# Layer 2's grouped attention: weighed values of two units in one step on TensorE, and bias and least value in one VectorE instruction per head

## The chip, the cores and the metric

One core of one Trainium2 chip runs the whole program once. The metric is device time in microseconds; a time given for a kernel is the median of several runs. A profile is one further execution, taken by the hardware profiler.

## The reference

The reference is a decoder of four layers, each with a self-attention, a cross-attention and a feed-forward part, on x of 8 x 128 x 128. The change is in the third layer's self-attention ("layer 2", counted from 0). It gets the normed x (8 batches of 128 tokens, 128 wide):

```python
qkv = inputs @ W_qkv
q = qkv[..., :Q_DIM].reshape(B, S, NUM_Q_HEADS, HEAD_DIM).transpose(0, 2, 1, 3)     # 32 heads of 64
k = qkv[..., Q_DIM:Q_DIM + KV_DIM].reshape(B, S, NUM_HEADS, HEAD_DIM).transpose(0, 2, 1, 3)   # 16 heads
v = qkv[..., Q_DIM + KV_DIM:].reshape(B, S, NUM_HEADS, HEAD_DIM).transpose(0, 2, 1, 3)
k = jnp.repeat(k, NUM_QUERIES, axis=1)
v = jnp.repeat(v, NUM_QUERIES, axis=1)
rel = (pos[None, :] - pos[:, None]).astype(jnp.float32)
bias = ALIBI_SLOPES[:, None, None] * rel[None, :, :]
scores = jnp.einsum('bhqd,bhkd->bhqk', q, k) / math.sqrt(HEAD_DIM) + bias[None]
scores = jnp.where(causal[None, None], scores, -jnp.inf)
attn = jax.nn.softmax(scores, axis=-1)
out = jnp.einsum('bhqk,bhkd->bhqd', attn, v)
```

The heads' results are put side by side and multiplied with an output matrix, and the product is added to x. All is float32.

## The kernel before, in words

Each engine runs its own list of instructions in order, written out by hand, stage after stage; they wait for each other on counting semaphores (`g["scored"](n)` is a wait until n units are scored). In this stage the batches go in two halves of four. The 16 key heads go in 4 groups of 4 (2 pairs of key heads, hence 8 query heads). A unit is one batch, one key head of each of the group's two pairs, and the two query heads of each: four heads' scores of 128 x 128 in one PSUM bank of 128 x 512. A half has 32 units (`UNITS`), 8 to a group (`GU`); units k and k+1 with k even form a pair that differs in the key head alone.

A unit passes through these works. The loop over `step` puts them in every engine's list, each work some steps behind the first:

- S, TensorE, L2445, at even steps, for units k = step and step + 1 at once: the scores, by matmuls on the two row halves of the array (64 x 128), into banks 0 and 1. It waits until the previous pair's banks are read (`masked`).
- VectorE, `scores_dve`, L2523 and L2527, at step k: one SCALAR_TENSOR_TENSOR takes minus one eighth of the scores less the bias, 128 x 512, from the bank into a tile in SBUF (`masked`); one TENSOR_REDUCE over that tile gives each head's least value per row (`lowest`).
- ScalarE, L2499, at step k: four exponentials of 128 x 128, with the sums.
- VectorE, L2564, at step k + 1: the reciprocal of the sums. GpSimd, L2509: times it.
- T, TensorE, L2427, at step k + 3: four turns (transposes). ScalarE, L2490, at the same step: copies the turned bank into one of three SBUF tiles (`probs`).
- V, TensorE, L2416, at step k + 4: the weighed values, matmuls on the two column halves of the array (128 x 64), into bank 5 or 6. VectorE, L2554, at the same step: copies them out (`oT`).
- O, TensorE, L2402, at step k + 5: the output projection, summed up in bank 7.
- P, TensorE, L2364 or L2368, at each step of the first three groups: one of the 8 parts of the next group's projection (`project_part`), all through bank 4. ScalarE (even parts) and VectorE (odd parts) copy it out, in `project_part_out`, L378.

TensorE's list in an even step is O, V, T, S, P, in an odd one O, V, T, P. ScalarE's in each step: the copy of L2490, the copy-out of P, the exponentials. VectorE's: the copy-out of V, L2523, L2527, the copy-out of P, the reciprocal. After a half's last step VectorE copies bank 7 into x (L2566). Some works of the stages before and behind are put in between at certain steps (`layer2_cross_ahead_pe` and others).

`masked_peaks_dve` (L586) is a helper that other stages use already: one TENSOR_TENSOR_REDUCE for each of four heads. It adds a mask to the scores, scales, writes the tile, and leaves the least or largest value of each row.
Of the kernel before, what the change touches and what calls it, by code (L numbers as in the profile page):

```python
# [11 lines left out]
ALU = mybir.AluOpType  # L12
# [19 lines left out]
KC = 4  # L32
QH, KVH, DH = 32, 16, 64
NPAIR = KVH // 2
FF = 512
FI = 256
MIN_F, MAX_F = 3, 10
# [102 lines left out]
def build_program(nc, d, out):  # L140
    with ExitStack() as ctx:
# [2132 lines left out]

        def layer1_experts_pool(pool):
            second_rows_pool(pool, e1, 0)
            pool.iota(rel, pattern=[[1, P]], base=0, channel_multiplier=-1,
                      allow_small_or_imprecise_dtypes=True).then_inc(*pool_step.next())
            pool.wait_ge(*pool_step.now())
            pool.tensor_tensor(rel, rel, causal[:, :], ALU.add).then_inc(rel_ready.sem, 1)  # L2280
            rows_and_results_pool(pool, e1, "L2_attn")

        def layer1_experts_dve(dve):
# [29 lines left out]
        b2_wq, b2_wk, b2_wv = w_qkv[:, 0:2048], w_qkv[:, 2048:3072], w_qkv[:, 3072:4096]  # L2313
        b2m = Moved(signal, "AV" * 32)
        b2g = {n: signal(n, total) for n, total in (
            ("scored", 2 * UNITS), ("masked", 2 * UNITS), ("lowest", 2 * UNITS), ("exped", 2 * UNITS),
            ("inverse", 2 * UNITS), ("over_sum", 2 * UNITS), ("probs_turned", 2 * UNITS), ("probs", 2 * UNITS),
            ("valued", 2 * UNITS), ("oT", 2 * UNITS), ("projected", 2 * UNITS))}
        FIRST_BANKS = ((6, 2, 3, 0, 4, 5, 6, 2), (4, 6, 5, 2, 3, 4, 6, 5))
# [28 lines left out]
        def layer2_attention_pe(pe):  # L2348
# [23 lines left out]
            for i in range(2):  # L2372
                U0 = UNITS * i
                if i:
                    pe.wait_ge(*xs["L2_attn"](1))
                    pe.wait_ge(*norm["L2_attn"]["xn1"](1))
                pe.matmul(banks[7][:, :], ident[:, :], x_half(i), start=True, stop=False)
                for part in range(8):
                    if i:
                        if part == 0:  # L2380
                            pe.wait_ge(*m.out(32 * i - 1))
                        if part == 1:
                            pe.wait_ge(*g["oT"](U0))
                        if part == 4:
                            pe.wait_ge(*g["probs"](U0))
                    project_part(i, 0, part)
                if i == 0:
                    pe.wait_ge(*m.out(last_first(0, 0)))
                for step in range(UNITS + 5):
                    if i == 0 and step == LATE + 1:  # L2390

                        pe.wait_ge(*m.out(31))
                        turn_x_pe(pe, "L2_attn", 1, 4)
                    if i == 1:
                        layer2_cross_ahead_pe(pe, step)
                    k = step - 5
                    if k >= 0:
                        u, r, gg = k // 2 % PER, k % 2, k // GU
                        pe.wait_ge(*g["oT"](U0 + k + 1))
                        for j in range(2):  # L2400
                            c = (2 * (2 * gg + j) + r) * P
                            o = pe.matmul(banks[7][:, u * P:(u + 1) * P], b2["oT"][k % 2][:, j * P:(j + 1) * P],  # L2402
                                          b2_wo[:, c:c + P], start=False, stop=k == UNITS - 1 and j == 1)
                        o.then_inc(g["projected"].sem, 1)
                    k = step - 4
                    if 0 <= k < UNITS:

                        gg, u, r = k // GU, k // 2 % PER, k % 2
                        pe.wait_ge(*g["probs"](U0 + k + 1))
                        pe.wait_ge(*(g["oT"](U0 + k - 1) if k >= 2 else m.out(last_first(i, 5 + k))))  # L2410
                        if k % GU == 0:
                            pe.wait_ge(*m.out(32 * i + 8 * gg + 6))
                            pe.wait_ge(*m.out(32 * i + 8 * gg + 7))
                        for j in range(2):
                            for t in range(2):
                                o = pe.matmul(banks[5 + k % 2][64 * t:64 * t + 64, j * P:(j + 1) * P],  # L2416
                                              b2["v"][gg % 2][:, 4 * u + 2 * j + r, :],
                                              b2["p"][(U0 + k) % 3][:, (2 * j + t) * P:(2 * j + t + 1) * P], start=True,
                                              stop=True)
                        o.then_inc(g["valued"].sem, 1)  # L2420
                    k = step - 3
                    if 0 <= k < UNITS:

                        pe.wait_ge(*g["over_sum"](U0 + k + 1))
                        pe.wait_ge(*(g["probs"](U0 + k - 1) if k >= 2 else m.out(last_first(i, 2 + k))))
                        for j in range(4):
                            o = pe.transpose(banks[2 + k % 2][:, j * P:(j + 1) * P],  # L2427
                                             b2["a"][(U0 + k) % 6][:, j * P:(j + 1) * P], ident[:, :])
                        o.then_inc(g["probs_turned"].sem, 1)
                    k = step  # L2430
                    if k >= UNITS:
                        continue
                    gg, u, r = k // GU, k // 2 % PER, k % 2
                    if r == 0:
                        if k % GU == 0:
                            pe.wait_ge(*m.out(32 * i + 8 * gg + 4))
                            pe.wait_ge(*m.out(32 * i + 8 * gg + 5))
                        if U0 + k >= 2:
                            pe.wait_ge(*g["masked"](U0 + k))
                        for jj in range(2):  # L2440
                            for s in range(2):
                                for rr in range(2):
                                    at = (2 * jj + s) * P
                                    p, c = slice(64 * rr, 64 * rr + 64), slice(u * P, (u + 1) * P)
                                    o = pe.matmul(banks[rr][:, at:at + P], b2["qT"][gg % 2][p, 2 * jj + s, c],  # L2445
                                                  b2["kT"][gg % 2][p, jj, c], start=True, stop=True)
                                    if jj == 1 and s == 1:
                                        o.then_inc(g["scored"].sem, 1)
                    if gg + 1 < GROUPS:
                        project_part(i, gg + 1, k % GU)  # L2450

# [19 lines left out]
        def layer2_attention_act(act):  # L2471
            g = b2g
            for i in range(2):
                U0 = UNITS * i
                for part in range(8):
                    project_part_out(act, "A", i, 0, part)
                for step in range(UNITS + 5):
                    if i == 0 and step == 3:

                        act.wait_ge(*e1["returned"][1](16 * TILES))  # L2480
# [34 lines left out]
        def scores_dve(dve, i, k):  # L2515

            g = b2g
            gg, r, n = k // GU, k % 2, UNITS * i + k
            tile, h0 = b2["a"][n % 6], 4 * (2 * gg + r)
            dve.wait_ge(*g["scored"](n + 1))  # L2520
            if n >= 6:
                dve.wait_ge(*g["probs_turned"](n - 5))
            dve.scalar_tensor_tensor(tile, banks[r][:, :], -1.0 / np.sqrt(DH).item(),  # L2523
                                     bias[:, h0:h0 + 4, :].rearrange("p h t -> p (h t)"), ALU.mult,
                                     ALU.subtract).then_inc(g["masked"].sem, 1)
            dve.wait_ge(*g["masked"](n + 1))
            dve.tensor_reduce(b2["mn"][n % 8], tile.rearrange("p (j t) -> p j t", t=P), AX.X,  # L2527
                              ALU.min).then_inc(g["lowest"].sem, 1)
            if gg + 1 < GROUPS:
                project_part_out(dve, "V", i, gg + 1, k % GU)  # L2530

        def layer2_attention_dve(dve):
            g = b2g
            dve.wait_ge(*biases(8))
            for i in range(2):
                U0 = UNITS * i
                for part in range(8):
                    project_part_out(dve, "V", i, 0, part)
                for step in range(UNITS + 5):

                    if i == 0 and step in (8, 9):
                        add_two_dve(dve, e1, 1, step - 8)
# [3 lines left out]
                        centre_dve(dve, "L2_attn", 1)  # L2546
                    if i == 1:
                        layer2_cross_ahead_dve(dve, step)
                    k = step - 4
                    if 0 <= k < UNITS:  # L2550
                        dve.wait_ge(*g["valued"](U0 + k + 1))
                        if U0 + k >= 2:
                            dve.wait_ge(*g["projected"](U0 + k - 1))
                        dve.tensor_copy(b2["oT"][k % 2], banks[5 + k % 2][:, 0:2 * P]).then_inc(g["oT"].sem, 1)  # L2554
# [52 lines left out]
        def layer2_cross_ahead_pe(pe, step):  # L2607
            if step == UNITS + 1:
                pe.wait_ge(*weights("L2_xattn"))
                pe.wait_ge(*b2g["masked"](2 * UNITS))  # L2610
                turn_x_pe(pe, "L2_xattn", 0, 0)
                project_tokens_half_pe(pe, c2m, 1, W["L2_xattn_Wv"][:, :], ctxT, 0)
                project_tokens_half_pe(pe, c2m, 4, W["L2_xattn_Wv"][:, :], ctxT, 1)
# [1051 lines left out]
```

## Time and profile before

| | |
|---|---|
| median of 3 runs | 1161.05 us (1158.6 to 1166.68) |
| profiled execution | 1152.89 us, span from the first to the last instruction 1151.2 us |
| granted TensorE clock, mean over the span | 0.910 |
| busy, share of the span | TensorE 79%, VectorE 61%, ScalarE 52%, GpSimd 40% |
| this stage | first scores at 591.5 us, last copy into x at 813.4 us |

Times in the rows are microseconds from the span's start. A row of a timeline has start, duration, engine (PE TensorE, PEld its weight loads, DVE VectorE, ACT ScalarE, POOL GpSimd), line, operation, output<-inputs and shape, and the number of instructions merged into the row. A square bracket tells how long the engine stood idle ahead of it and what ended that. Matmuls are pipelined, and their ends are modelled; so the distance from start to start is what one of them costs, and its duration runs into the next one's.

### The profile page before, as it was taken

To read this page: it belongs to the slowest core of one execution; us is meant where nothing else is said; L and a number is where in the kernel's file an instruction comes from. 1 tells how busy PE (TensorE), PEld (TensorE's weight loads), DVE (VectorE), ACT (ScalarE), POOL (GpSimd) and SP (SyncE) were. 2 spreads that over 40 slices of the span, in tenths; PEclk is the share of its full clock that TensorE was granted. 3 is DMA by queue.
4 is the path that set the end of the run, shared out by engine and by line. 5 is a ranking of instruction groups with operands and counts; after the bars stand their busy time and mean duration, and the time that the engine had idled before them with its cause. 6 is when DMAs were issued, how large, how long until landed. Compare 5 with 4: busy or idle time off the path is not lost. (4 is left out here: it accounts for less than half of the span.)

```text
span 1151.2 us, 22384 instructions
## 1 busy us (share of the span) xinstructions
PE 906.7 (79%) x7744; PEld 667.2 (58%) x7744; DVE 701.0 (61%) x2404; ACT 598.3 (52%) x1670; POOL 455.9 (40%) x563
## 2 busy tenths in 40 slices
PE   5448887785699887848989988998878994287697
PEld 3315555453696456638957765676437883144587
DVE  4677885664336665552348765665677666777543
ACT  1128885572356756734657774776203222366244
POOL 3189883783453134535533331333321003111244
PEclk9769998996799988958999999999989998598789
DMA  8990000004374200053710000000303000000072
GB/s 260 145 136 3 2 1 20 2 2 127 99 233 175 88 2 2 20 157 110 240 33 2 1 1 2 2 1 1 124 1 147 1 1 19 0 1 1 20 220 93
DMA packets 75856, 71.85 MB, mean 62 GB/s; under 512 B 23752, under 2 KB 62528, under 8 KB 74432
## 3 DMA queue, kind: packets, MB, share of 16 engines
q1 hardware_dynamic: 71712, 61.84, 20.5%
q0 software_dynamic: 4032, 8.57, 2.0%
q8 instruction: 63, 1.03, 0.4%
q14 instruction: 49, 0.40, 0.1%
HBM read 54.93 MB, written 15.98 MB: 62 GB/s over the span
## 5 line engine op out<-in xcount | busy, mean ns | idle before, releaser
L2509 POOL TENSOR_TENSOR arena<-arena 128x512 f32<-128x512 f32 x64 | 66.6, 1041 | 151.6 <-DVE arena L2564 151.6
L2499 ACT ACTIVATE arena<-arena 128x128 f32<-128x128 f32 x256 | 99.2, 390 | 21.4 <-DVE arena L2527 21.2
L324 POOL TENSOR_TENSOR norm_rstd<-norm_std,minus_half 128x4 f32<-128x4 f32 x24 | 25.6, 1065 | 192.4 <-DVE norm_std L319 192.2
L1489 ACT ACTIVATE arena<-bank,w_L_ffn_b1T 128x128 f32<-128x128 f32 x192 | 54.8, 368 | 59.9 <-PE bank L1478 59.9
L1375 POOL DMA_INDIRECT results_two<-arena,places x60 | 58.4, 973 | 57.9 <-DVE arena L1370 54.2
L2523 DVE SCALAR_TENSOR_TENSOR arena<-bank,bufA 128x512 f32<-128x512 f32 x64 | 43.8, 684 | 30.6 <-PE bank L2445 30.6
L551 PE MATMUL bank<-arena 128*128 128x512 f32 x64 | 35.7, 645 | 22.6 <-DVE arena L511 18.8
L2828 ACT ACTIVATE arena<-bank 128x512 f32<-128x512 f32 x36 | 21.5, 598 | 60.0 <-PE bank L1197 59.9
L1009 ACT ACTIVATE arena<-bank 128x512 f32<-128x512 f32 x64 | 36.4, 598 | 28.0 <-PE bank L985 27.5
L2364 PE MATMUL bank<-xnT,w_qkv 128*128 128x512 f32 x96 | 49.7, 617 | 1.6 <-ACT arena L378 1.6
L2416 PE MATMUL bank<-arena 128*64 128x128 f32 x512 | 42.1, 285 | 10.5 <-ACT arena L2490 10.3
L378 ACT ACTIVATE arena<-bank 128x512 f32<-128x512 f32 x36 | 21.5, 596 | 54.4 <-PE bank L2364 35.4
L2402 PEld LDWEIGHTS bank<-arena 128*128 128x128 f32 x256 | 36.6, 191 | 21.9 <-issue 12.6
L1500 PE MATMUL bank<-bufB,arena 128*128 128x128 f32 x368 | 48.7, 276 | 0.3 <-ACT arena L1489 0.3
L2499 ACT ACTIVATION_READ_ACCUMULATOR arena<-arena 128x1 f32 x256 | 48.4, 189 | 0.0
L1370 DVE TENSOR_TENSOR arena<-bank,arena 128x128 f32<-128x128 f32 x40 | 11.6, 291 | 56.3 <-PE bank L1500 54.8
L2554 DVE COPY arena<-bank 128x256 f32<-128x256 f32 x64 | 26.8, 419 | 30.5 <-PE bank L2416 29.6
L2527 DVE TENSOR_REDUCE arena<-arena 128x4 f32<-128x512 f32 x64 | 43.9, 686 | 2.2
L1500 PEld LDWEIGHTS bank<-bufB,arena 128*128 128x128 f32 x368 | 44.9, 192 | 0.5 <-ACT arena L1489 0.5
L2402 PE MATMUL bank<-arena 128*128 128x128 f32 x256 | 41.2, 284 | 2.5 <-DVE arena L2554 1.9
L2427 PE MATMUL bank<-ident,arena 128*128 128x128 f32 x256 | 42.0, 287 | 1.0 <-POOL arena L2509 1.0
L378 ACT ACTIVATE xnT<-bank 128x512 f32<-128x512 f32 x21 | 12.5, 595 | 57.4 <-PE bank L338 57.4
(524 smaller groups left out, 2721.6 us busy)
## 6 DMA issues: line engine op xcount, KB each, us to landing
bufB<-in_L_ffn_w SPq DMA_DIRECT2D x28, 256.0 KB
bufA<-in_L_ffn_w SPq DMA_DIRECT2D x2, 2048.0 KB, 9.8
bufB<-in_L_ffn_W SPq DMA_DIRECT2D x2, 2048.0 KB, 11.3
arena<-in_L_ffn_W SPq DMA_DIRECT2D x16, 256.0 KB
bufB<-in_L_ffn_w SPq DMA_DIRECT2D x2, 2048.0 KB, 11.8
rows_two<-blank SPq DMA_DIRECT2D x4, 960.0 KB, 14.2
bufA<-in_L_ffn_W SPq DMA_DIRECT2D x12, 256.0 KB
arena<-in_L_ffn_w SPq DMA_DIRECT2D x12, 256.0 KB
```

What stands on the lines that cost most here:

```text
L1009: act.activation(m["p"][n % 4], banks[4 + n % 2][:, :], ACT.Copy).then_inc(s["probs"].sem, 1)
L1375: pool.indirect_dma_start(e["results_d"][h], bass.IndirectOffsetOnAxis(ap=places[:, h, i:i + 1], axis=0), e["out"][n % 24], None).then_inc ...
L1489: o = act.activation(e["hidden"][n % 3][:, f, :], banks[2 + n % 3][:, f * P:(f + 1) * P], ACT.Gelu, bias=b1[:, f:f + 1])
L1500: o = pe.matmul(result, e["hidden"][n % 3][:, f, :], w[:, f * P:(f + 1) * P], start=f == 0, stop=f == FF // P - 1)
L2364: o = pe.matmul(bank[:, :], w[:, c * P:(c + 1) * P], xnT[:, i * BANK:(i + 1) * BANK], start=True, stop=True)
L2402: o = pe.matmul(banks[7][:, u * P:(u + 1) * P], b2["oT"][k % 2][:, j * P:(j + 1) * P], b2_wo[:, c:c + P], start=False, stop=k == UNITS - 1 ...
L2416: o = pe.matmul(banks[5 + k % 2][64 * t:64 * t + 64, j * P:(j + 1) * P], b2["v"][gg % 2][:, 4 * u + 2 * j + r, :], b2["p"][(U0 + k) % 3][: ...
L2427: o = pe.transpose(banks[2 + k % 2][:, j * P:(j + 1) * P], b2["a"][(U0 + k) % 6][:, j * P:(j + 1) * P], ident[:, :])
L2499: o = act.activation(tile, tile, ACT.Exp, bias=b2["mn"][n % 8][:, j:j + 1], scale=-1.0, accum_out=b2["sm"][n % 8][:, j:j + 1])
L2509: pool.tensor_tensor(tile, tile, bc(b2["rs"][n % 4], 2, P), ALU.mult).then_inc(g["over_sum"].sem, 1)
L2523: dve.scalar_tensor_tensor(tile, banks[r][:, :], -1.0 / np.sqrt(DH).item(), bias[:, h0:h0 + 4, :].rearrange("p h t -> p (h t)"), ALU.mult, ...
L2527: dve.tensor_reduce(b2["mn"][n % 8], tile.rearrange("p (j t) -> p j t", t=P), AX.X, ALU.min).then_inc(g["lowest"].sem, 1)
```

## The change

TensorE's list gets another order: in even steps V of two units (step - 5 and step - 4), S, T, P; in odd steps O of two units (step - 6 and step - 5), T, P. VectorE copies out the two units' values at the even steps. There is one step more in each half. On VectorE the two instructions of a unit become four of `masked_peaks_dve`, one per head, which leave the least value at once; S then waits for `lowest`, as `masked` is gone. The helper adds the bias ahead of the scale, so `rel` is written 8 times as large. The loop on GpSimd is the same, as is the order of ScalarE's work.

```diff
-            pool.iota(rel, pattern=[[1, P]], base=0, channel_multiplier=-1,
+            pool.iota(rel, pattern=[[int(ROOT_DH), P]], base=0, channel_multiplier=-int(ROOT_DH),
...
-                for step in range(UNITS + 5):
+                for step in range(UNITS + 6):
...
-                    k = step - 5
-                    if k >= 0:
+                    for k in ((step - 6, step - 5) if step % 2 else ()):
+                        if not 0 <= k < UNITS:
+                            continue
                         u, r, gg = k // 2 % PER, k % 2, k // GU
                         pe.wait_ge(*g["oT"](U0 + k + 1))
...
-                    k = step - 4
-                    if 0 <= k < UNITS:
-
+                    for k in (() if step % 2 else (step - 5, step - 4)):
+                        if not 0 <= k < UNITS:
+                            continue
                         gg, u, r = k // GU, k // 2 % PER, k % 2
                         pe.wait_ge(*g["probs"](U0 + k + 1))
...
-                    k = step - 3
-                    if 0 <= k < UNITS:
-
-                        pe.wait_ge(*g["over_sum"](U0 + k + 1))
-                        pe.wait_ge(*(g["probs"](U0 + k - 1) if k >= 2 else m.out(last_first(i, 2 + k))))
-                        for j in range(4):
-                            o = pe.transpose(banks[2 + k % 2][:, j * P:(j + 1) * P],
-                                             b2["a"][(U0 + k) % 6][:, j * P:(j + 1) * P], ident[:, :])
-                        o.then_inc(g["probs_turned"].sem, 1)
                     k = step
-                    if k >= UNITS:
-                        continue
-                    gg, u, r = k // GU, k // 2 % PER, k % 2
-                    if r == 0:
+                    if k < UNITS and k % 2 == 0:
+                        gg, u = k // GU, k // 2 % PER
...
-                            pe.wait_ge(*g["masked"](U0 + k))
+                            pe.wait_ge(*g["lowest"](U0 + k))
...
+                    k = step - 3
+                    if 0 <= k < UNITS:
+
+                        pe.wait_ge(*g["over_sum"](U0 + k + 1))
+                        pe.wait_ge(*(g["probs"](U0 + k - 1) if k >= 2 else m.out(last_first(i, 2 + k))))
+                        for j in range(4):
+                            o = pe.transpose(banks[2 + k % 2][:, j * P:(j + 1) * P],
+                                             b2["a"][(U0 + k) % 6][:, j * P:(j + 1) * P], ident[:, :])
+                        o.then_inc(g["probs_turned"].sem, 1)
+                    k, gg = step, step // GU
                     if gg + 1 < GROUPS:
                         project_part(i, gg + 1, k % GU)
...
-            dve.scalar_tensor_tensor(tile, banks[r][:, :], -1.0 / np.sqrt(DH).item(),
-                                     bias[:, h0:h0 + 4, :].rearrange("p h t -> p (h t)"), ALU.mult,
-                                     ALU.subtract).then_inc(g["masked"].sem, 1)
-            dve.wait_ge(*g["masked"](n + 1))
-            dve.tensor_reduce(b2["mn"][n % 8], tile.rearrange("p (j t) -> p j t", t=P), AX.X,
-                              ALU.min).then_inc(g["lowest"].sem, 1)
+            masked_peaks_dve(dve, tile, banks[r], lambda j: bias[:, h0 + j, :], -1.0 / ROOT_DH, ALU.min, b2["mn"][n % 8],
+                             g["lowest"])
...
-                    k = step - 4
-                    if 0 <= k < UNITS:
+                    for k in (() if step % 2 else (step - 5, step - 4)):
+                        if not 0 <= k < UNITS:
+                            continue
                         dve.wait_ge(*g["valued"](U0 + k + 1))
```

## Rows read from the trace of the kernel before

**Rows 1.** Busy us by stretch: A:B, length, engines (instructions), clock, DMA share, GB/s.

```profile
716.00:778.00 62.00, 60.84 (x512) 44.76 (x508) 42.60 (x92) 45.28 (x182) 20.72 (x20) 1.00 0.01 1
778.00:803.00 25.00, 20.47 (x205) 15.54 (x205) 15.61 (x36) 17.74 (x78) 9.36 (x9) 1.00 0.00 1
```

The engines stand in the order PE, PEld, DVE, ACT, POOL.

**Rows 2.** The same view for line L2490 alone: ScalarE's busy us (instructions), clock, DMA.

```profile
726.00:751.00 25.00, 4.61 (x8) 1.00 0.01 2
778.00:802.00 24.00, 4.60 (x8) 1.00 0.00 1
```

**Rows 3.** Timeline of TensorE, one pair of units with projections (second half).

```profile
742.81 1.13 PE L2364 MATMUL bank<-xnT,w_qkv 128*128 128x512 f32 x2
743.77 0.61 PE L2402 MATMUL bank<-arena 128*128 128x128 f32 x4
744.31 0.66 PE L2416 MATMUL bank<-arena 128*64 128x128 f32 x8
744.90 0.66 PE L2427 MATMUL bank<-ident,arena 128*128 128x128 f32 x4
745.39 1.02 PE L2364 MATMUL bank<-xnT,w_qkv 128*128 128x512 f32 x2
746.25 0.61 PE L2402 MATMUL bank<-arena 128*128 128x128 f32 x4
746.79 0.66 PE L2416 MATMUL bank<-arena 128*64 128x128 f32 x8
747.38 0.66 PE L2427 MATMUL bank<-ident,arena 128*128 128x128 f32 x4
747.96 1.16 PE L2445 MATMUL bank<-arena 64*128 64x128 f32 x16
749.05 0.48 PE L2368 MATMUL bank<-w_qkv,xnT 128*128 128x256 f32 x1
```

**Rows 4.** Timeline of ScalarE in the same pair.

```profile
743.97 0.60 ACT L378 ACTIVATE arena<-bank 128x512 f32<-128x512 f32 x1 [1.30 <-PE bank L2364]
744.46 0.39 ACT L2499 ACTIVATE arena<-arena 128x128 f32<-128x128 f32 x1
...
746.00 0.58 ACT L2490 ACTIVATE arena<-bank 128x512 f32<-128x512 f32 x1
```

**Rows 5.** Timeline of all engines, a pair of units without projections (second half).

```profile
795.40 0.57 ACT L2490 ACTIVATE arena<-bank 128x512 f32<-128x512 f32 x1
...
795.87 0.39 ACT L2499 ACTIVATE arena<-arena 128x128 f32<-128x128 f32 x1
796.02 0.66 PE L2416 MATMUL bank<-arena 128*64 128x128 f32 x8 [1.05 <-ACT arena L2490]
...
796.61 0.66 PE L2427 MATMUL bank<-ident,arena 128*128 128x128 f32 x4
...
796.73 0.42 DVE L2554 COPY arena<-bank 128x256 f32<-128x256 f32 x1 [1.03 <-PE bank L2416]
...
797.20 1.16 PE L2445 MATMUL bank<-arena 64*128 64x128 f32 x16
...
798.39 0.69 DVE L2523 SCALAR_TENSOR_TENSOR arena<-bank,bufA 128x512 f32<-128x512 f32 x1 [1.24 <-PE bank L2445]
...
799.84 0.40 ACT L2499 ACTIVATE arena<-arena 128x128 f32<-128x128 f32 x1 [1.85 <-DVE arena L2527]
...
801.39 0.57 ACT L2490 ACTIVATE arena<-bank 128x512 f32<-128x512 f32 x1
```

**Rows 6.** Timeline of VectorE in another stage: the helper's instruction, first and last of four.

```profile
158.72 0.28 DVE L591 CUSTOM_DVE_ANT_0 arena<-bank,window 128x128 f32<-128x128 f32 x1
...
159.34 0.29 DVE L591 CUSTOM_DVE_ANT_0 arena<-bank,window 128x128 f32<-128x128 f32 x1
```

**Rows 7.** Timeline of TensorE in another stage: 8-row matmuls, then 32-column ones.

```profile
450.71 0.51 PE L1985 MATMUL bank<-bufA,arena 8*128 8x128 f32 x12
451.16 0.32 PE L2001 MATMUL bank<-arena 128*32 128x128 f32 x4
```

More of the change, by code:

```diff
@@ L34 @@
 NPAIR = KVH // 2
+ROOT_DH = 8.0
 FF = 512
@@ L2315, in build_program @@
         b2g = {n: signal(n, total) for n, total in (
-            ("scored", 2 * UNITS), ("masked", 2 * UNITS), ("lowest", 2 * UNITS), ("exped", 2 * UNITS),
+            ("scored", 2 * UNITS), ("lowest", 2 * UNITS), ("exped", 2 * UNITS),
             ("inverse", 2 * UNITS), ("over_sum", 2 * UNITS), ("probs_turned", 2 * UNITS), ("probs", 2 * UNITS),
@@ L2476, in layer2_attention_act @@
                     project_part_out(act, "A", i, 0, part)
-                for step in range(UNITS + 5):
+                for step in range(UNITS + 6):
                     if i == 0 and step == 3:
@@ L2538, in layer2_attention_dve @@
                     project_part_out(dve, "V", i, 0, part)
-                for step in range(UNITS + 5):
+                for step in range(UNITS + 6):
                     if i == 0 and step in (8, 9):
@@ L2609, in layer2_cross_ahead_pe @@
                 pe.wait_ge(*weights("L2_xattn"))
-                pe.wait_ge(*b2g["masked"](2 * UNITS))
+                pe.wait_ge(*b2g["lowest"](2 * UNITS))
                 turn_x_pe(pe, "L2_xattn", 0, 0)
```

## The prediction

> **What bounds the kernel now.** I read the busy time by stretch first. While a half still projects, TensorE is busy 60.84 of 62 us and ScalarE, VectorE and GpSimd much less; in a half's last group, which projects nothing, TensorE is busy 20.47 of 25 us, and no engine is full. The granted clock is 1.00 throughout (its upper level, 2.4 GHz), and the DMA share is 0.01 at most, so no transfer bounds this stage [rows 1]. Then the pace: ScalarE's copy of the turned weights (L2490) runs once a unit, and 8 fall into 25.0 us with projections and 8 into 24.0 us without: 6.25 and 6.0 us for a pair of units [rows 2].
>
> In the following, for unit k: S are the scores (of two units), T the four turns, V the weighed values, O the output projection, P one projection part of the next group.
>
> TensorE's timeline for one pair, start to start: P 0.96, O 0.54, V 0.59, T 0.49, P 0.86, O 0.54, V 0.59, T 0.58, S 1.09; sum 6.24, the whole pace: with projections TensorE's own queue is the bound [rows 3]. The same operation costs more beside one of another shape. T takes 0.49 ahead of P and 0.58 ahead of S, P 0.86 after T and 0.96 after S. So leaving a shape costs about 0.10, and entering full shape from the row halves of S 0.10. I read O as 0.44 plus 0.10 for leaving, T as 0.43 plus 0.06 for entering from the column halves of V, V as 0.44 plus 0.05 and 0.10. Six such changes a pair today.
>
> ScalarE runs beside that with little to spare. From its copy-out of P, 0.49 to the first exponential, 1.54 to the end of four, 0.58 for the copy of the weights [rows 4]; this copy releases V two steps later. Around that loop today: 0.49 + 1.54 + 0.58 + 0.05 (copy to V) + V 0.59 + T 0.58 + S 1.09 + 1.16 (P's start to its copy-out, 742.81 to 743.97) = 6.08 [rows 3 to 5]. That is 0.17 under TensorE's 6.25, so it is the next bound.
>
> Without projections the loop is the bound, and its rows add up: copy's end to V 0.05, V to T 0.59, T to S 0.59, S to VectorE's first instruction 1.19, two VectorE instructions 1.45, exponentials 1.55, copy 0.57: 5.99, the measured pace [rows 5].
>
> **The change, part by part.** (1) TensorE's order. An even step becomes V, V, S, T, P, an odd one O, O, T, P. Three changes of shape a pair remain: into V, from V straight to S, out of S. By the figures above: V pair 0.59 + 0.44 = 1.03; S 1.09; T after S 0.43 + 0.11 = 0.54; P 0.86; O, O 0.88; T 0.43; P 0.86 + 0.10 = 0.96. Sum 5.79, against 6.25. The direct change from V's column halves to S's row halves is not in this stage. The nearest row is 8-row matmuls followed by 32-column ones: the second starts 0.06 before the modelled end of the first (450.71 + 0.51 against 451.16), as T does after V (744.31 + 0.66 against 744.90: 0.07) [rows 3, 7]. Bounds: 0.1 less (no cost) and 0.5 more (a whole unit's V exposed); I take the ordinary price.
>
> (2) With TensorE at 5.79, ScalarE's loop decides. The loop no longer holds T ahead of S, since T now follows, and V's odd partner is ready earlier and runs ahead of the wait. So: 0.49 + 1.54 + 0.58 + 0.05, then V to S 0.44 + 0.10 = 0.54, S 1.09, T 0.54, P to its copy-out 1.16 - 0.11 = 1.05. Sum 5.88. The gain is 6.25 - 5.88 = 0.37, not the 0.46 that TensorE saves. This holds for pairs whose values and scores run beside projections: even steps 4 to 22, 10 intervals in each half, 20 in all: 7.4 us. Bounds: 0.46 (TensorE's own sum) and 0 (the loop a little longer than composed).
>
> (3) Without projections (even steps 24 to 30: 4 intervals a half, 8 in all) S starts at 0.05 + 0.54 = 0.59 after the copy's end, VectorE at 1.78.
>
> The new VectorE instruction runs elsewhere in this kernel, from a bank with a mask, 128x128, four in a row: first to last start 0.62, the last 0.29 long, so 0.91 for a unit. With 0.05 to the release, as from the copy to V, that is 0.96 against today's 1.45, and the exponentials could start at 2.74 [rows 5, 6].
>
> Here another wait is later: ScalarE must first copy the unit before, whose T now stands behind S. T starts at 0.59 + 1.09 = 1.68, takes 0.66 and 0.05 to the release, the copy starts at 2.39, and the exponentials follow 0.47 behind it (795.40 to 795.87): 2.86. Then 1.55 + 0.57 gives 4.98, against 5.99: 1.01 each, 8.1 us. So 0.12 of VectorE's saving is wasted. Bounds: 0.64 (only T taken out of the loop, with VectorE as slow as today) and 1.13 (T's place free).
>
> The Trainium skill bears on this instruction: its page "VectorE: DVE Perf Modes", section "The DRAIN you can't avoid", says that the next operation doesn't start until the pipeline has emptied, which speaks against four short instructions in the place of two long ones. The rows show four starts 0.21 apart (0.62 over three) at 0.28 to 0.29 each, so each starts before the one ahead of it has ended [rows 6]; they decide. By the rule a unit would take 4 x 0.285 = 1.14, the exponentials start at 2.97, and the whole gain be 0.9 us less.
>
> (4) What costs nothing. VectorE's saving while projecting is hidden behind the loops of (2). S now waits for the least value instead of the masked scores: S to VectorE 1.19, two units of 0.91 and a reciprocal of about 0.2 end 3.2 us after S starts, and the next S comes 4.98 or 5.88 after it. Queued behind S are T and P, and ScalarE waits for both; so if that slack of 1.7 us went, the loop would grow by the rest. O of the later unit waits for its copy-out, V 0.66 + 0.05 + copy 0.42 after V's start [rows 5]; S and T stand between and cover it. O then has T behind it, needed by ScalarE's next copy at 2.86 + 1.55 = 4.41 without projections; it is through at 0.05 + 0.54 + 1.09 + 0.54 + 0.88 + 0.71 = 3.81. The distances scaled by 8 are set up once, by the same instructions.
>
> (5) Starts and ends of the halves. Each has one step more. In the first half's end T no longer waits behind V, which may save one round of T 0.66 and copy 0.57; in the second half's end the query projection of the next stage stands ahead of the last V instead of covering its copy-out, which may cost 0.66 + 0.05 + 0.42. I take 0 for both together, bounds -1.3 and +1.3. At the starts a shorter VectorE leg may save 0.5 each; I take 0.
>
> **Sum.** 7.4 + 8.1 = 15.5 us off the profiled execution's 1152.89 us (span 1151.2): 1137.4, or 1.34% less. The median of the three runs, 1161.05, lies 0.7% above that execution; the same share off it gives 1145.4 us.
>
> **Rivals.** *Half of it.* With projections the pace stays at 6.25: the loop of (2) was at 6.08, so 0.17 of waits that I don't see, on each of 20 intervals, would leave TensorE idle where it now saves. For it: two bounds lie within 0.2 us of each other. Against: the same way of adding gave 5.99 without projections, to the hundredth. Then 8.1 us are left: 1152.9.
>
> *Slower: the straight change from column halves to row halves.* Its price comes once a pair, between V and S, in the loop in both stretches. Each 0.1 us takes 2.8 us over 28 intervals; from 0.55 us extra the kernel is slower than before, and at 1 us by 12 us: 1173. For it: the pair of shapes has no row in this stage. Against: the nearest row shows no extra at all [rows 7].
>
> *Given back behind the stage,* by a wait that is not bound to it: then 1161. Against: no transfer is under way here [rows 1], and the next stage starts from x, which this one writes last.
>
> That V doesn't stand side by side is part of the first: in the last group the odd unit's V goes before the wait and TensorE idles between the two; this costs nothing, as counted in (3).
>
> **Chances.** Forecast 0.66, half of it 0.20, given back 0.09, slower 0.05. The forecast's own range, with the bounds of (2), (3) and (5): 1139 to 1150. To hold 8 in 10 I add the half case and the scatter of the runs before (2.5 us below and 5.6 above their median): 1137 to 1156. About 1%, 11.6 us, is what a measurement of this kernel can tell from no change. The forecast lies beyond it by 4 us, nearly all its chance: faster 0.65; the half case, what is given back and the rest: 0.30; slower 0.05.
>
> **What would show it.** In the stretch with projections 8 copies (L2490's line) should take 23.5 us instead of 25.0, in the last group 19.9 instead of 24.0. TensorE should wait about 0.1 us a pair before the second V with projections, and S start 0.54 after that V. After S, T first, then its copy, then the exponentials without a gap: a gap there means VectorE is the later one. The four VectorE instructions should start 0.21 apart. I am wrong if the first matmul of S comes more than 0.3 us after the last of V, if the pace with projections stays over 6.1, or if the stage gets 15 us shorter and the whole doesn't.

## The result, and the profile after

The changed kernel takes 1146.5 us in the median of four runs, the kernel before 1161.2: a ratio of 0.985, with the interval 0.981 to 0.989. The forecast was 1145.4 us.

The profiled execution took 1145.82 us (span 1144.1). That is only 7.1 us under the one of before, 1152.89. The stage itself, from its first scores to the start of its last copy into x, went from 221.9 us (591.5 to 813.4) to 206.1 (596.5 to 802.5): 15.8 us less, where 15.5 were forecast. All the rest, the same instructions in both, took 929.2 us in the profile of before and 938.0 in that of after. A stage 15 us shorter in a whole that isn't was a sign of being wrong in the prediction, and these two profiles look half like it; the medians, 14.7 us apart, don't. The section on the experiments shows that the rest scatters about as much without the change.

The pace, from the windows on line L2491 (ScalarE's copy of the turned weights, L2490 before; columns as in [rows 2]):

```profile
733.00:756.60 23.60, 4.69 (x8) 1.00 0.01 2
770.50:790.60 20.10, 4.70 (x8) 1.00 0.01 2
```

Eight copies in 23.6 us and in 20.1: 5.90 and 5.03 us a pair, where [rows 2] had 6.25 and 6.0. The forecast was 5.88 and 4.98. The busy time by stretch (columns as in [rows 1]):

```profile
714.00:772.00 58.00, 57.07 (x519) 42.33 (x518) 32.73 (x197) 46.51 (x189) 20.95 (x21) 1.00 0.01 2
772.00:790.00 18.00, 15.27 (x169) 12.76 (x168) 10.26 (x79) 14.72 (x64) 7.28 (x7) 1.00 0.01 2
```

VectorE is busy 56% of the first stretch, after 69% in [rows 1]; the granted clock is still 1.00. TensorE looks as full as before, 57.07 of 58 us, but its modelled ends hide short waits. The next two views show one. TensorE's timeline for a pair with projections, against [rows 3]:

```profile
734.29 1.24 PE L2418 MATMUL bank<-arena 128*64 128x128 f32 x16
735.46 1.16 PE L2436 MATMUL bank<-arena 64*128 64x128 f32 x16
736.55 0.66 PE L2446 MATMUL bank<-ident,arena 128*128 128x128 f32 x4
737.04 1.02 PE L2365 MATMUL bank<-xnT,w_qkv 128*128 128x512 f32 x2
737.90 1.05 PE L2404 MATMUL bank<-arena 128*128 128x128 f32 x8
738.79 0.60 PE L2446 MATMUL bank<-ident,arena 128*128 128x128 f32 x4
739.23 1.02 PE L2365 MATMUL bank<-xnT,w_qkv 128*128 128x512 f32 x2
740.18 0.55 PE L2418 MATMUL bank<-arena 128*64 128x128 f32 x6
```

Start to start: V pair 1.17, S 1.09, T 0.49, P 0.86, O pair 0.89, T 0.44, P 0.95; sum 5.89. The V pair costs 0.14 more than its 1.03. S follows V straight, and its start lies 0.07 ahead of V's modelled end (734.29 + 1.24 against 735.46), as at the other changes of shape here and in [rows 3] (0.07 to 0.08). ScalarE in the same pair, against [rows 4]:

```profile
737.24 0.60 ACT L2491 ACTIVATE arena<-bank 128x512 f32<-128x512 f32 x1 [0.89 <-PE bank L2446]
738.10 0.60 ACT L379 ACTIVATE arena<-bank 128x512 f32<-128x512 f32 x1 [0.26 <-PE bank L2365]
738.60 0.39 ACT L2500 ACTIVATE arena<-arena 128x128 f32<-128x128 f32 x1
...
740.13 0.58 ACT L2491 ACTIVATE arena<-bank 128x512 f32<-128x512 f32 x1
```

ScalarE waits for P (0.26 ahead of the copy-out) and then does the copy-out, the exponentials and the copy, which ends at 740.71. V of the next pair's first unit has started at 740.18, and its last matmul at 740.56; at their pitch of 0.11 the second unit's V could start at 740.67. It starts at 740.77, right behind the end of the copy. Its weight loads name that copy as what they waited for:

```profile
740.76 0.42 PEld L2418 LDWEIGHTS bank<-arena 128*64 128x64 f32 x8 [0.17 <-ACT arena L2491]
```

So ScalarE's loop holds TensorE. The copy-out to the exponentials 0.50, to the copy 1.53, the copy 0.58 and its release 0.05, then the second V to S 0.59, S 1.09, T 0.49 and P to its copy-out 1.06 make 5.89.

A pair without projections, all engines, against [rows 5]:

```profile
774.66 0.57 ACT L2491 ACTIVATE arena<-bank 128x512 f32<-128x512 f32 x1
...
775.29 0.66 PE L2418 MATMUL bank<-arena 128*64 128x128 f32 x8 [0.78 <-ACT arena L2491]
...
775.87 1.16 PE L2436 MATMUL bank<-arena 64*128 64x128 f32 x16
...
776.97 0.66 PE L2446 MATMUL bank<-ident,arena 128*128 128x128 f32 x4
777.07 0.29 DVE L592 CUSTOM_DVE_ANT_0 arena<-bank,bufA 128x128 f32<-128x128 f32 x1 [0.65 <-PE bank L2436]
...
777.66 0.60 ACT L2491 ACTIVATE arena<-bank 128x512 f32<-128x512 f32 x1 [0.89 <-PE bank L2446]
...
777.71 0.29 DVE L592 CUSTOM_DVE_ANT_0 arena<-bank,bufA 128x128 f32<-128x128 f32 x1
...
778.15 0.39 ACT L2500 ACTIVATE arena<-arena 128x128 f32<-128x128 f32 x1
...
779.69 0.58 ACT L2491 ACTIVATE arena<-bank 128x512 f32<-128x512 f32 x1
```

Four instructions of VectorE go from 777.07 to 778.00. The exponentials start at 778.15 all the same, 0.49 behind the start of the copy at 777.66, without a gap: the copy is the later one, and it waited for T, which now stands behind S. That is the wait forecast in the place of VectorE's.

The four instructions start 0.21 apart (777.07 and 777.71 are the first and the last), at 0.29 each: each starts before the one ahead of it has ended, as in [rows 6]. The rule that the prediction weighed is from the Trainium skill's page "VectorE: DVE Perf Modes", section "The DRAIN you can't avoid": the next operation doesn't start until the pipeline has emptied. The same paragraph adds that a next operation that is not held starts earlier, which the prediction left out; the 0.21 measured here agree with that, and the 1.14 a unit of the rule without the addition didn't come.

The end of the second half, TensorE and VectorE:

```profile
800.62 0.66 PE L2418 MATMUL bank<-arena 128*64 128x128 f32 x8
801.32 0.42 DVE L2552 COPY arena<-bank 128x256 f32<-128x256 f32 x1 [3.12 <-PE bank L2418]
801.80 0.71 PE L2404 MATMUL bank<-arena 128*128 128x128 f32 x4 [0.53 <-DVE arena L2552]
802.55 0.69 DVE L2564 COPY x<-bank 128x512 f32<-128x512 f32 x1 [0.81 <-PE bank L2404]
```

TensorE stands idle for 0.53 us between the last V and the last O, since the query projection has already run.

### The profile page after: what moved, and what is told of

It is laid out like the page before. It is cut to its first block and busy times, and to the rows that moved or that the text cites. A ratio compares the mean times of both kernels' runs of the same rounds, so it can differ in the third digit from the quotient of the medians.

```text
span 1144.1 us, 22768 instructions
## 1 busy us (share of the span) xinstructions
PE 901.5 (79%) x7744; PEld 669.3 (58%) x7744; DVE 672.4 (59%) x2788; ACT 599.0 (52%) x1670; POOL 455.9 (40%) x563
## 3 DMA queue, kind: packets, MB, share of 16 engines
q8 instruction: 63, 1.03, 0.4%
## 5 line engine op out<-in xcount | busy, mean ns | idle before, releaser
L2510 POOL TENSOR_TENSOR arena<-arena 128x512 f32<-128x512 f32 x64 | 66.6, 1041 | 135.0 <-DVE arena L2562 135.0
L592 DVE CUSTOM_DVE_ANT_0 arena<-bank,bufA 128x128 f32<-128x128 f32 x256 | 58.1, 284 | 16.2 <-PE bank L2436 16.0
L2826 ACT ACTIVATE arena<-bank 128x512 f32<-128x512 f32 x36 | 21.6, 599 | 63.0 <-PE bank L1198 63.0
L379 DVE COPY arena<-bank 128x512 f32<-128x512 f32 x36 | 24.9, 691 | 48.6 <-PE bank L2365 34.3
L2491 ACT ACTIVATE arena<-bank 128x512 f32<-128x512 f32 x64 | 37.6, 587 | 29.3 <-PE bank L2446 29.3
L1010 ACT ACTIVATE arena<-bank 128x512 f32<-128x512 f32 x64 | 36.5, 599 | 26.6 <-PE bank L986 26.1
L1371 DVE TENSOR_TENSOR arena<-bank,arena 128x128 f32<-128x128 f32 x40 | 11.6, 291 | 57.8 <-PE bank L1501 56.3
L2418 PEld LDWEIGHTS bank<-arena 128*64 128x64 f32 x512 | 26.6, 136 | 31.4 <-ACT arena L2491 16.3
L2093 POOL TENSOR_TENSOR arena<-arena 128x512 f32<-128x512 f32 x32 | 32.4, 1040 | 26.4 <-DVE arena L592 26.4
L592 DVE DVE_READ_ACCUMULATOR2_ANT arena<- 128x1 f32 x512 | 42.3, 83 | 0.0
L784 ACT ACTIVATE arena<-arena 128x512 f32<-128x512 f32 x32 | 20.2, 632 | 42.1 <-POOL arena L806 41.7
```

Source lines behind the costliest of these rows:

```text
L379: return eng.activation(dst, src, ACT.Copy) if who == "A" else eng.tensor_copy(dst, src)
L592: o = dve.tensor_tensor_reduce(tile[:, c], scores[:, c], masks(j), scale, start, ALU.add, op, mx[:, j:j + 1])
L1010: act.activation(m["p"][n % 4], banks[4 + n % 2][:, :], ACT.Copy).then_inc(s["probs"].sem, 1)
L2491: act.activation(b2["p"][(U0 + k) % 3], banks[2 + k % 2][:, :], ACT.Copy).then_inc(g["probs"].sem, 1)
L2510: pool.tensor_tensor(tile, tile, bc(b2["rs"][n % 4], 2, P), ALU.mult).then_inc(g["over_sum"].sem, 1)
```

## Experiments

The theory is that of the prediction: with projections TensorE's queue and ScalarE's loop lie close together, and the longer one decides; without projections the loop over V, S, VectorE or T, and ScalarE decides. "P pair" is the time of a pair with projections, "last pair" that of one in a half's last group, both from the timeline (start of S to the next start of S, in those pairs of the second half that no other work disturbs). "Stage" runs from the first scores to the start of the last copy into x. "Rest" is the span less the stage. Ratios are to the kernel before on the same chip.

| kernel | P pair | last pair | stage | rest | ratio (interval) |
|---|---|---|---|---|---|
| before | 6.25 | 6.00 | 221.9 | 929.2 | |
| before, again | 6.25 | 6.00 | 222.0 | 937.7 | |
| changed | 5.90 | 5.03 | 206.1 | 938.0 | 0.985 (0.981 to 0.989) |
| e1, VectorE alone | 6.25 | 5.52 | 216.9 | 936.6 | 0.997 (0.994 to 1.000) |
| e2, order alone | 5.90 | 5.41 | 210.3 | 936.0 | 0.992 (0.989 to 0.995) |
| e3, T ahead of S | 6.09 | 5.52 | 213.7 | 934.8 | 0.992 (0.988 to 0.995) |
| e4, T first | 5.80 | 5.00 | 203.0 | 931.0 | 0.983 (0.978 to 0.988) |
| e5, copy-outs swapped | 5.76 | 5.03 | 201.1 | 930.5 | 0.984 (0.979 to 0.989) |
| e6, single units | 6.05 | 5.04 | 209.7 | 939.7 | 0.990 (0.984 to 0.996) |
| e7, e4 and reciprocal first | 5.80 | 4.93 | 202.7 | 939.1 | 0.986 (0.982 to 0.990) |
| e10, together | 5.76 | 4.93 | 200.3 | 940.7 | 0.978 (0.973 to 0.983) |
| e11, query behind V | 5.90 | 5.03 | 205.5 | 932.6 | |

**The two halves of the change, each alone.** e1 puts the VectorE part on the kernel before:

```diff
-            dve.scalar_tensor_tensor(tile, banks[r][:, :], -1.0 / np.sqrt(DH).item(), ...
-            dve.tensor_reduce(b2["mn"][n % 8], ...
...
+            masked_peaks_dve(dve, tile, banks[r], lambda j: bias[:, h0 + j, :], -1.0 / ROOT_DH, ALU.min, ...
```

> The kernel before with the VectorE change alone (four instructions per unit in place of two), TensorE's order as before. Theory of two loops: with projections TensorE's own queue decides, so the pair stays at 6.25 us; without them the loop gets 0.05 + 0.59 + 0.59 + 1.19 + 0.96 + 1.55 + 0.57 = 5.50 instead of 5.99. Gain 8 x 0.49 = 3.9 us, about 0.3%. Rival (VectorE's work decides in both stretches): the pair with projections gets shorter too, to about 5.8, and the gain is over 12 us.

Measured: 6.25 and 5.52. VectorE's saving does nothing where TensorE's queue decides, and shortens the loop of the last group. The stage got 5.1 us shorter rather than 3.9: two pairs in which VectorE also has other work gained too. One interval of S fell from 7.04 to 6.35 in the first half, beside additions of the stage before, and one from 7.75 to 7.18 in the second, beside the norm of the next stage.

e2 is the changed kernel with the two old instructions, hence TensorE's order alone.

> The changed kernel with the two old VectorE instructions, so the new order of TensorE alone. Theory of two loops: with projections 5.90 us a pair, as with the whole change; without them 0.05 + 0.54 + 1.19 + 1.45 + 1.55 + 0.57 = 5.35. Gain against the kernel before 20 x 0.35 + 8 x 0.64 = 12.1 us, about 1.0%. Rival (VectorE decides): with projections the pair stays over 6.1.

Measured: 5.90 and 5.41, the stage 11.6 us shorter; of the 0.06 above 5.35, 0.05 is V to S, 0.59 instead of 0.54. The rival is out: with the old VectorE work the P pair is the same 5.90. In the disturbed pairs of the first half 6.32 and 6.23 are left, where the whole change has 5.90. The two parts alone give 5.1 and 11.6, together 15.8: they overlap by 0.9, nearly all of it in the last group, where 0.48 and 0.59 a pair make 0.97 together.

**T's place against the number of changes of shape.** e3, TensorE's works in even steps (their order, not the code):

```text
-    V, V, S, T, P
+    V, V, T, S, P
```

> The changed kernel with the turns T put back ahead of the scores S in even steps (V, V, T, S, P): four changes of shape a pair instead of three, and T back in ScalarE's loop. Theory of two loops: with projections 0.49 + 1.54 + 0.58 + 0.05 + 0.54 + 0.58 + 1.09 + 1.16 = 6.03 us a pair against 5.90; without them 0.05 + 0.54 + 0.59 + 1.19 + 0.96 + 1.55 + 0.57 = 5.45 against 5.03. 20 x 0.13 + 8 x 0.42 = 6 us longer than the changed kernel. Rival (only the number of changes of shape counts, at 0.15 each): 6.05 with projections, and 5.03 unchanged without them, where TensorE has idle time.

Measured: 6.09 and 5.52, where V to T takes 0.59 and not the 0.54 of the sums. The last group decides between the two: TensorE has idle time there, and still the pair grows by 0.49, since T stands in the loop again. The rival's unchanged 5.03 is out.

**The pairing without T's place, and T's place without the pairing.** e6 keeps T behind S and VectorE's four instructions, but O and V run one unit in every step, as before:

```diff
-                    for k in (() if step % 2 else (step - 5, step - 4)):
...
+                    k = step - 4
...
```

> The changed kernel without the pairing: O and V of one unit in every step as before, but T behind S in even steps and the four VectorE instructions as in the changed kernel. Five changes of shape a pair. Theory of two loops: with projections TensorE's own queue decides: 0.54 + 0.59 + 1.09 + 0.54 + 0.86 + 0.54 + 0.59 + 0.49 + 0.86 = 6.10 us a pair against 5.90, so the pairing is worth 0.20 there; without projections ScalarE's loop is nearly that of the changed kernel, 5.03 to 5.08, so the pairing is worth nothing there. Rival (the pairing brings the gain in both stretches): 6.25 with projections and over 5.3 without.

Measured: 6.05 and 5.04. So putting two units side by side is worth 0.15 us a pair with projections (6.05 to 5.90; the sum had 0.20) and nothing in the last group. The other 0.20 with projections (6.25 to 6.05) comes from T's place behind S, which also saves one change of shape, since e1 shows no gain from VectorE there. In the last group the gain comes from T's place and from VectorE.

**Which loop holds 5.90.** e5 changes one string: VectorE copies out the even parts of the projection and ScalarE the odd ones. TensorE's order is that of the changed kernel.

```diff
-        b2m = Moved(signal, "AV" * 32)
+        b2m = Moved(signal, "VA" * 32)
```

> The changed kernel with the projection's copy-outs swapped: VectorE takes the even parts, ScalarE the odd ones, so P of an even step stands no longer between S and the exponentials in ScalarE's list. Order of TensorE as in the changed kernel. Theory of two loops: ScalarE's loop with projections loses its tie to P, and TensorE's own 5.79 us a pair shows instead of 5.90; nothing changes without projections (5.03). 20 x 0.11 = 2.2 us shorter than the changed kernel's stage. Rival (5.90 is TensorE's own queue): 5.90 stays.

Measured: 5.76 and 5.03. TensorE's timeline of e5 for one pair:

```profile
731.62 1.02 PE L2365 MATMUL bank<-xnT,w_qkv 128*128 128x512 f32 x2
732.57 1.09 PE L2418 MATMUL bank<-arena 128*64 128x128 f32 x16
733.59 1.16 PE L2436 MATMUL bank<-arena 64*128 64x128 f32 x16
734.69 0.66 PE L2446 MATMUL bank<-ident,arena 128*128 128x128 f32 x4
735.18 1.03 PE L2369 MATMUL bank<-w_qkv,xnT 128*128 128x256 f32 x4
736.05 1.05 PE L2404 MATMUL bank<-arena 128*128 128x128 f32 x8
736.94 0.60 PE L2446 MATMUL bank<-ident,arena 128*128 128x128 f32 x4
```

The V pair now takes 1.02 to S in the place of 1.17: the wait inside it is gone, and the same list of TensorE runs at 5.76. In the changed kernel ScalarE's loop held it, by 0.14 a pair. Here TensorE's own sum shows, 0.03 under the 5.79 of the forecast, mostly because T after S takes 0.49 and not 0.54. The stage got 5.0 us shorter and not 2.2, since the start of the halves gained, too: the first copy of the turned weights comes 7.8 us after the first scores instead of 9.3, in the second half 16.5 after the copy into x instead of 16.9, and the first pair of each half takes 5.03 instead of 5.90. Against that the pair in which the projections end takes 5.60 instead of 5.03.

**T first.** e4 takes T ahead of V in even steps: still three changes of shape, but T is neither in ScalarE's loop nor behind S (again the order of the works):

```text
-    V, V, S, T, P
+    T, V, V, S, P
```

> The changed kernel with the turns T first in even steps (T, V, V, S, P): three changes of shape a pair as in the changed kernel, but T neither in ScalarE's loop nor behind S. Theory of two loops: with projections ScalarE's loop falls to about 5.45 and TensorE's own queue decides at 5.79 us a pair against 5.90; without projections ScalarE's copy is no longer late and VectorE's leg decides: 0.05 + 0.54 + 1.19 + 0.96 + 1.55 + 0.57 = 4.86 against 5.03. 20 x 0.11 + 8 x 0.17 = 3.6 us shorter than the changed kernel. Rival (TensorE's queue decides already at 5.90, whatever ScalarE does): 5.90 and 5.03 unchanged.

Measured: 5.80 as the theory had it, but 5.00 in the last group and not 4.86. e4's timeline says why:

```profile
777.70 0.17 DVE L2562 RECIPROCAL arena<-arena 128x4 f32<-128x4 f32 x1
...
777.95 1.04 POOL L2510 TENSOR_TENSOR arena<-arena 128x512 f32<-128x512 f32 x1 [2.16 <-DVE arena L2562]
...
779.05 0.66 PE L2413 MATMUL bank<-ident,arena 128*128 128x128 f32 x4 [0.70 <-POOL arena L2510]
...
779.63 1.09 PE L2427 MATMUL bank<-arena 128*64 128x128 f32 x16
...
780.66 0.60 PE L2445 MATMUL bank<-arena 64*128 64x128 f32 x6
```

T, now first, waits 0.70 us for GpSimd, which waits for a reciprocal that VectorE does only behind the scores; V and S stand behind T. A wait that had lain in cover became the next one. e7 puts that reciprocal ahead of the scores at even steps:

```diff
...
+                    first = step >= 4 and step % 2 == 0
+                    if first:
+                        inverse(step - 1)
                     k = step
                     if k < UNITS:
                         scores_dve(dve, i, k)
+                    if not first:
+                        inverse(step - 1)
```

> The kernel with T first, and VectorE's reciprocal of the odd unit put ahead of the scores at even steps. In the kernel with T first, T waited 0.7 us a pair for GpSimd in the stretch without projections. Theory: the loop there went S 1.19, scores 0.85, reciprocal and on to GpSimd 0.25, GpSimd 1.04, on to T 0.06, T 0.58, V pair 1.03 = 5.00; with the reciprocal earlier GpSimd is early too, and the leg over ScalarE decides at 4.86. 8 x 0.14 = 1.1 us less; with projections 5.80 unchanged. Rival (another wait holds 5.00): 5.00 unchanged.

Measured: 5.80 and 4.93 (one of the last pairs, in the second half, takes 5.13; e10 has the like). The rival's 5.00 is out, but half of the 0.14 came. V, released late, takes 0.59 to S there, 0.05 more than composed, as in the changed kernel.

**The end of the second half.** e11 moves the next stage's query projection behind the last V.

> The changed kernel with the next stage's query projection put behind the last V instead of ahead of it, in the second half's last even step. Theory: the projection covers the last copy-out of V again, so the second half's end (from the copy of the turned weights of unit 28 to the copy into x) falls from 12.79 us to about 12.0, as before the change. Rival (the end is longer because of the additional step itself): 12.8 unchanged.

From the copy of unit 28's turned weights to the copy into x the changed kernel takes 12.8 us, the kernel before 12.0, e11 12.2. The projection's place made most of the 0.8.

**The rest of the kernel.** One more look at the kernel before:

> The kernel before once more, one look. Theory: the stage takes 221.9 us again from its first scores to its last copy into x, while the rest, the same code in all runs, lies anywhere between 929 and 938 us as in the other profiles. Rival (the change lengthens the stages around it): the rest is 929 us again, as in the first profile of before.

The stage repeats to 0.1 us. The rest was 937.7 this time, and lies between 929.2 and 940.7 over the twelve profiles, without order by kernel: both ends are met by kernels whose other stages are alike. The first profile of before fell on the low end, that of after near the high one; so two single executions showed half of the difference. Of the 8.5 us between the two profiles of the kernel before, 7.4 lie behind the stage (337.8 and 345.2 us), where the granted clock was 0.88 on the mean in the first and 0.84 in the second; why it was lower isn't shown. In the profile of the changed kernel 5.0 us more lie ahead of the stage, at the same mean clock of 0.89; where these come from stays open.

Nothing of the gain was given back behind the stage that the medians could show: over the nine kernels with an interval, the stages got 133.7 us shorter in all, and the medians 132.8.

**Together.** e10 joins the swapped copy-outs, T and the odd reciprocal ahead from step 24 on, and the query projection behind V.

> What the runs so far point to, on the changed kernel: the projection's copy-outs swapped (VectorE the even parts); T first and the odd reciprocal ahead of the scores from step 24 on only, where nothing is projected; the next stage's query projection behind the last V of the second half. Theory: 5.76 us a pair with projections, 4.93 without, and the second half's end 0.7 us shorter. The stage: 201.1 of the kernel with swapped copy-outs, less 8 x 0.10 and about 1: 199 us, against 206.1 of the changed kernel and 221.9 before; about 1.9% faster than before. Rival (the edits hinder each other, VectorE now being the fuller engine): over 5.9 with projections and no shorter than 201 us.

Measured: 5.76 and 4.93, the stage 200.3 us, 1137.8 us in the median against 1163.4 before: ratio 0.978 (0.973 to 0.983). Stage and median are the shortest here, though the interval of the ratio overlaps those of e4, e5 and e7. The expected 199 were not reached: the pair in which the order changes takes 5.95 in each half where e5 has 5.60, one later pair 5.14, and the first half's end is 0.4 longer than in e5.

## The prediction, point by point

The stage's 15.8 us, by the copies' starts in the two profiles:

| part | forecast | measured |
|---|---|---|
| 20 intervals with projections | 7.4 | 8.05 (63.15 to 58.98 us in the first half, 63.83 to 59.95 in the second) |
| 8 intervals without | 8.1 | 8.0 (24.14 to 20.14 in each half) |
| ends of the halves, together | 0 | -0.2 (0.55 shorter, 0.76 longer) |
| starts of the halves | 0 | 0.0 |

(1) TensorE's order: right, and shown by e5, where its own sum of 5.79 measured 5.76. The straight change from column to row halves costs what the others do; the slower rival had its price there and is out.

(2) ScalarE's loop as the next bound: right, 5.90 for 5.88, and shown by e5. Two terms were mis-sized and, by luck, made up for each other. V to S takes 0.59 and not 0.54 where V had to wait (e5, where it hadn't, has the 0.54); T after S takes 0.49 and not 0.54. e2 shows that VectorE isn't in this loop, and e6 that pairing gives 0.15 of the 0.35.

(3) Without projections: right, 5.03 for 4.98, with the later wait that was named: ScalarE's copy behind T. The 0.05 is V to S again. e3 shows T's share. e4 and e7 show what lay behind it: first GpSimd, then VectorE's leg.

(4) One step failed: "VectorE's saving while projecting is hidden behind the loops". It holds for the ordinary pair (e1: 6.25 unchanged), but not for those in which VectorE has other work, too: the additions of the stage before, this stage's norm of its second half, and the norm of the next stage. There 6.49, 6.80 and 6.40 of the first half became 5.90, and 7.91 of the second became 6.88. e2, without the saving, has 6.32, 5.90, 6.23 and 7.37 in their places. So in these 20 intervals TensorE's order alone gave 6.8 us (63.15 to 59.74, and 63.83 to 60.45) and not the 7.4 of the sum, and VectorE's saving gave the other 1.26, which the sum had at nothing. That the total came within 0.65 of the forecast is in part luck: two misses of opposite sign.

(5) The ends: each moved the way that was said, by 0.55 and 0.76 inside the bounds of 1.3; e11 shows the cause of the second, and e6 that the first hangs on the pairing, since that end takes 8.60 us with single units, 8.45 before and 7.90 in the changed kernel. That VectorE's shorter leg would save up to 0.5 at the starts showed nowhere.

(6) The median: 1146.5 for 1145.4. The profiled execution was forecast at 1137.4 and took 1145.82, since the rest came out 8.8 us longer. With a rest that scatters over 11.5 us, the stage's 15.8 for 15.5 is what the prediction got right; the last microsecond of the median is luck.

## What to carry to other kernels

Add up the loops, not only the queues: start-to-start distances, with each release and each change of shape, gave both paces to 0.05 us, and named the wait that would come next; what they missed were the pairs in which an engine off the loop has other work. An instruction that stands in a queue ahead of the one a loop needs belongs to the loop, even where its engine has idle time; moving it behind or far ahead can be worth more than a faster instruction (in the last group 0.49 us a pair for T's place, e3 to the changed kernel, and 0.38 for VectorE's instructions, e2 to the changed kernel). Compare single profiles by stage: the whole of two executions hid half of this change.

## What the runs showed of the hardware

The changes of shape on TensorE that stand in these rows cost alike: the straight change from column halves to row halves has the same 0.07 us as those from and to full shape, and in e5, where V doesn't wait, a V pair takes 1.02 to S where 1.03 was composed from the price of the others. A group of matmuls that waited costs 0.05 us more, as at an entry, even if the shape stays: 0.59 from the second V to S in the changed kernel, 0.54 in e5. And four one-head instructions of VectorE that add, scale and reduce take 0.93 us to the end of the last (777.07 to 778.00), where the two wide ones took 1.42 (798.39 to 799.81 in the kernel before); each starts 0.21 after the one ahead.
